# Last layer of a graph network: two products for three, one Newton run for two groups, a signal per gate, counts in bf16 halves

## The chip, the cores and the metric

One core of a Trainium2 chip. The metric is the device time of one execution in microseconds, the median of three runs. TensorE is PE, VectorE DVE, ScalarE ACT, GpSimd POOL, SyncE SP.

## What is computed

Four graph layers over 100,000 nodes of 128 features and 25,000 edges sorted by destination, each with a residual and a layer norm:

```python
x = _layernorm(x + L0(x)); x = _layernorm(x + L1(x)); x = _layernorm(x + L2(x))
x = _layernorm(x + L3(x, edge_type))            # L3, the last layer:
msg = h[src] @ W_msg.T + b_msg + edge_embed[clip(edge_type, 0, 8)]
m = segment_sum(msg, dst)                       # zero for a node without edges
gi, gh = m @ W_ih.T + b_ih, h @ W_hh.T + b_hh
r, z = sigmoid(gi_r + gh_r), sigmoid(gi_z + gh_z)
n = tanh(gi_n + r * gh_n)
h_new = (1 - z) * n + z * h                     # gated unit
```

W_msg is folded into W_ih (wcT), and the type's embedding with the bias into a 9 x 384 table (wcE). So a node needs the sum of its source rows and a count for each of nine edge types.

## The kernel before, in words

Nodes go in groups of 1024 (8 tiles of 128), edges in slots: slot p*200+t lies in partition p. The program runs one stage after another; each stage is a software pipeline in which every engine runs its own list of (lag, body) pairs, in the order written, and group g's body runs in iteration g + lag. Rings are four deep, or two where a body indexes `r % 2`. All order between engines is by semaphores: a body waits for `q.done(name, g)` or, for a transfer, `q.moved(name, g, r)`.

Stages: set-up; AB (all nodes through the dense parts of the first layers); L0, the slots of layer 0; C1; a short softmax over the edges (L985 to L1078); L1; C2; L2; C3; L3. C1, C2 and C3 are the last layer for *all* nodes as if they had no edges, 33, 32 and 33 groups: 1024 columns a step, gates from the node's own row only, result stored to the output. L3 is the last layer for the edge slots: 50 steps of 512 slots, the sums made by a scan along the slots, results scattered over the output rows of nodes that do have edges. While C1, C2 and C3 run, POOL gathers the source rows of the next slot stage (L541), 200 transfers for each.

**A dense step** (function `gated`, `slot` false). SP loads x (L373, free after y of four groups earlier) and stores the result (L379, lag 7), in this order. PE: output turn `ot` (lag 3, L1180, waits for the last product and for ACT's copy), three gates for each half of the group (lag 1, L1165, a half's banks free after its sigmoids and its gate product on DVE), then the turn `tr` of the next x (lag 0, L1180); both turns use PSUM banks 0 and 1, so `tr` waits until y has read the output turn. ACT: tanh (L1530, lag 2), the final scale and shift of eight tiles (`last_`, L1436, lag 5), sigmoids of each half (L1539, L1540), copy of the turned x (L1450). DVE: the blend in three products `w` (L941, L943, L945: xT - n, times z, plus n), y = turned blend + x (L935), the gate products `tn` (L953), statistics (L735) and aggregates (L744), and the inverse root by 13 small Newton instructions `nw` (L908 to L920, then L914) on 8 elements a partition, one group after another:

```python
(4, nw(0)), (2, w(0)), (4, nw(1)), (2, w(1)), (4, nw(2)), (2, w(2)), (4, nw(3)), (3, y),
(1, tn(0)), (4, nw(4)), (1, tn_in if slot else tn(1)), (4, nw(5)),
(3, bn), (4, nw(6, 7, 8, 9, 10, 11, 12)), (3, ag_stage(q, "ag2", "bn2", st2, mv2, n))
```

**A slot step** (`slot` true). SP loads x (L497, after y four groups earlier), the mask of the scan (L501) and the type counts (L506). PE turns the output, x and the source rows (four tiles each, L1180), then `slot_gates` makes nine products of 512 columns (L1165), for gate k: whT on x, wcT on the summed rows, wcE on the counts (9 rows, f32). All nine carry one signal, g0, and the first of them waits for both sigmoids and both gate products (L953, L959) of the group before. ACT and DVE do as in a dense step with half the columns; DVE also scans (L792); POOL scatters four tiles (L576).

**Around it.** The set-up on DVE makes wcE (L715) and splits three bias rows into bf16 parts (L717 to L719); SP moves the parts (L352), and after both DVE clears the whole buffer (L723). In the softmax part `counts` (L1045) makes the ten counts for each slot by ten scans (L1049); SP sends them to DRAM (`send`, L457, in the block at L474 to L484), waits, loads rkq, sends the take and keep rows and then loads the first group of L1 (L373).

Of the kernel before, what the change touches and what calls it, by code (L numbers as in the profile page):

```python
# [13 lines left out]
P = 128  # L14
# [88 lines left out]
def gnn_program(nc, x, src, dst, etype, w0, gamma0, beta0, w1, attn, gamma2, beta2, w_self, w_neigh, b2,  # L103
# [17 lines left out]
    with ctx:  # L121
# [11 lines left out]
        cnt_d = nc.dram_tensor("cnt_d", [CNT, NS], F32)  # L133
# [41 lines left out]
        wcE = sb("wcE", [TYPES, 3 * D])  # L175
# [6 lines left out]
        nwt, nwi = sb("nwt", [P, 2, W]), sb("nwi", [P, W], I32)  # L182
# [18 lines left out]
        def c(k, n=1):  # L201
# [7 lines left out]
            "ts sc wt vq wq bn3 ag3 fd nm3 hn yw x3 g0 g1 sg0 sg1 th ot tn w nw sdp").split()}  # L209
# [18 lines left out]
        CG = "tr ev g0 g1 sg0 sg1 th ot tn:2 w:3 y bn2 ag2 nw:13 apa"  # L228
# [13 lines left out]
        ph["L3"] = phase(GS, "tr ts ev sc g0 sg0 th ot tn:2 w:3 y bn2 ag2 nw:13 apa", "ldx ldm ldc sct:4")  # L242
# [39 lines left out]
        parts = flat(BUF[0:1, 44:49, :]).bitcast(BF16)[:, 0:9 * D].rearrange("p (k w d) -> p k w d", k=3, w=3)  # L282
        part_f = BUF[0:1, 49:52, :]
# [18 lines left out]
        c_chain = flat(BUF[0:CNT, 52:54, :])[:, 0:P + 1]  # L302
        ohP = flat(BUF[:, 80:96, :])[:, 0:CNT * T].rearrange("p (k t) -> p k t", k=CNT)
# [13 lines left out]
        def _(sp):  # L317
# [35 lines left out]
            sp.wait_ge(bounce, 80)  # L353
# [98 lines left out]
            def moved(n):  # L452

                sp.wait_ge(bounce, 80 + 16 * n)
# [28 lines left out]
            moved(15)  # L483
# [9 lines left out]
            def load(g, r):  # L493
# [8 lines left out]
                if q.old(g):  # L502
                    sp.wait_ge(*q.done("g0", g - R))
                    hold()
                own = cnt_d[:, g * 4 * D:(g + 1) * 4 * D] if isinstance(g, int) else cnt_d[:, DS(g * (4 * D), 4 * D)]
                sp.dma_start(flat(ring(16, r, 4))[0:CNT], own).then_inc(rg["ldc"][r], 16)  # L506
# [142 lines left out]
        def gated_rings(slot):  # L649

            if slot:
                return (lambda r: ring(48, r, 4), lambda r: ring(72, r % 2, 4), lambda r: ring(80, r % 2, 4),
                        lambda r: ring(96, r % 2, 4))
            return (lambda r: ring(64, r), lambda r: ring(112, r % 2), lambda r: ring(128, r % 2),
                    lambda r: ring(96, r % 2))
# [3 lines left out]
        def _(dve):  # L659
# [41 lines left out]
            step(v.tensor_tensor(c(BZ), c(BIH + 1), c(BHH + 1), ALU.add), "cen")  # L701
# [13 lines left out]
            do(v.tensor_copy(wcE[:, :], PS[0:TYPES, 1, 0:3 * D]))  # L715
# [5 lines left out]
            dve.wait_ge(bounce, 80)  # L721
# [178 lines left out]
            def newton(q, k, g, r, n):  # L900

                if k:
                    dve.wait_ge(*q.done("nw", g, k))
                else:
                    dve.wait_ge(*q.done("ag2", g))
                vv, tt, yy = nwt[:, 0, 0:n], nwt[:, 1, 0:n], rs2[:, r, 0:n]
                if k == 0:
                    ins = v.tensor_scalar(vv, mv2[:, r, 0:n, 1], EPS, None, ALU.add)  # L908
                elif k == 1:
                    ins = v.tensor_scalar(nwi[:, 0:n], vv.bitcast(I32), 1, None, ALU.logical_shift_right)  # L910
                elif k == 2:
                    ins = v.tensor_scalar(yy.bitcast(I32), nwi[:, 0:n], -1.0, MAGIC, ALU.mult, ALU.add)
                elif k == 12:
                    ins = v.scalar_tensor_tensor(nm2[:, r, 0:n], mv2[:, r, 0:n, 0], -1.0, yy, ALU.mult, ALU.mult)  # L914
# [6 lines left out]
                ins.then_inc(st["nw"], 1)  # L921

            def gated(name):
# [3 lines left out]
                halves = 1 if slot else 2  # L927
                XT, RN, Z, Y = gated_rings(slot)

                def y(g, r):  # L930
                    dve.wait_ge(*q.done("ot", g))
                    if q.old(g, 2):
                        dve.wait_ge(*q.done("apa", g - 2))
                    source = PS[:, 3, :].rearrange("p (t d) -> p t d", d=D) if slot else wide(0)
                    v.tensor_tensor(Y(r), source, ring(X_, r, n), ALU.add).then_inc(st["y"], 1)  # L935

                def w(k):
                    def f(g, r):
                        dve.wait_ge(*(q.done("w", g, k) if k else q.done("th", g)))
                        if k == 0:  # L940
                            ins = v.tensor_tensor(XT(r), XT(r), RN(r), ALU.subtract)  # L941
                        elif k == 1:
# [675 lines left out]
```

## Time and profile before

| what | us |
|---|---|
| median of three runs (4233.31 to 4240.58) | 4233.48 |
| the profiled execution, its own time | 4231.11 |
| its span, first to last instruction | 4229.0 |
| of it C1, C2 and C3, first load to last store (1617 to 1988, 2410 to 2771, 3210 to 3578) | 371, 361, 368 |
| L3 (3578 to the end) | 651 |
| mean granted clock of PE, as a share of the upper level | 0.826 |

In the rows below, a line of a timeline has the start, the time from there to the end, the engine, the line of the program, the operation, what it writes and reads, shape and type, and how many instructions are merged; in brackets how long the engine had been idle and what ended that. PE's f32 products have two records each. A table of busy times has for each stretch its length, the busy time and count of PE, its weight loads, DVE, ACT and POOL, the granted clock, the mean busy share of the 16 DMA engines and GB/s.

### The profile page before, as it was taken

What the parts mean: (1) busy time and instruction counts of PE and PEld (TensorE: products, weight loads), DVE (VectorE), ACT (ScalarE), POOL (GpSimd) and SP (SyncE); (2) the same over time, 40 slices, a digit from 0 to 9 for tenths busy, and PEclk for the clock granted to TensorE, in tenths of its full rate; (3) what the DMA queues carried; (4) which work ended last, traced back from release to release, by engine and by line L of the source; (5) the groups of instructions that cost most, each with busy time, mean ns of one, the idle gap of its engine ahead of it and who ended that gap; (6) DMA issues with size and microseconds to landing.
All of it is one profiled execution on the core that took longest, in us unless ns stands there. A gap on an engine that the chain in (4) does not pass through costs nothing.

```text
span 4229.0 us, 57379 instructions
## 1 busy us (share of the span) xinstructions
PE 2803.6 (66%) x10425; PEld 1568.9 (37%) x10425; DVE 3242.1 (77%) x14187; ACT 2535.5 (60%) x6095; POOL 2060.6 (49%) x1962
## 2 busy tenths in 40 slices
PE   3888888888855555774143277635555775888885
PEld 1444444444432322432143144334443433333332
DVE  5888888899878886998875299966665997566665
ACT  2999999999944444775032267756664775233332
POOL 2555555566614557750077777114447750133333
PEclk7988888999976667997566699966768998999997
DMA  1444445555544433542286345324333442122221
GB/s 57 166 159 164 163 160 181 189 186 198 175 136 124 135 116 103 153 145 78 83 261 210 102 128 161 111 100 133 118 118 106 151 144 99 48 67 67 60 65 41
DMA packets 236149, 545.26 MB, mean 129 GB/s; under 512 B 45857, under 2 KB 102894, under 8 KB 235986
## 3 DMA queue, kind: packets, MB, share of 16 engines
q1 hardware_dynamic: 174386, 418.89, 29.8%
q0 software_dynamic: 61600, 124.68, 10.0%
q8 instruction: 44, 0.72, 0.1%
q14 instruction: 119, 0.97, 0.1%
HBM read 289.21 MB, written 261.51 MB: 130 GB/s over the span
## 4 chain that ended last, share of the span: by engine, by line
PE 30%; ACT 24%; DVE 20%; issue 16%; POOL 6%; DMA 2%; DVEq 1%; SPq 0%; ACTq 0%; POOLq 0%
PE PS L1165 26%; DVE st L735 6%; POOL t L576 6%; ACT BUF L1458 5%; ACT BUF L1507 4%; ACT BUF L1436 4%; PE PS L1180 4%; ACT BUF L1500 4%; ACT BUF L1450 2%; DVE mv L744 2%; ACT BUF L1540 1%; DVE nwt L918 1%; DVE BUF L874 1%; DVE BUF L935 1%; DVE rs L920 1%
## 5 line engine op out<-in xcount | busy, mean ns | idle before, releaser
L576 POOL DMA_INDIRECT t<-BUF,sci x600 | 625.1, 1042 | 895.2 <-ACT BUF L1436 478.0
L1180 PE MATMUL PS<-ident,BUF 128*128 128x128 f32 x2952 | 439.2, 294 | 508.6 <-DMA BUF<-t 124.8
L1165 PE MATMUL PS<-BUF,whT 128*128 128x512 f32 x1476 | 725.9, 630 | 69.8 <-DVE BUF L959 61.8
L541 POOL DMA_INDIRECT S<-t,srci x600 | 584.4, 974 | 189.0 <-issue 181.7
L1165 PE MATMUL PS<-BUF,ident 128*128 128x512 f32 x884 | 530.8, 724 | 162.2 <-ACT BUF L1436 162.2
L735 DVE BATCH_NORM_STATS2 st<-BUF 128x6 f32<-128x128 f32 x2952 | 605.0, 277 | 23.7 <-DMA BUF<-in_x_dram 10.8
L1180 PEld LDWEIGHTS PS<-ident,BUF 128*128 128x128 f32 x2952 | 354.7, 150 | 707.5 <-issue 402.9
L1436 ACT ACTIVATE BUF<-BUF,nm,rs 128x128 f32<-128x128 f32 x984 | 394.6, 481 | 221.8 <-DVE nm L914 221.6
L1458 ACT ACTIVATE BUF<-BUF,nm,rs 128x128 f32<-128x128 f32 x1184 | 470.5, 484 | 12.2 <-DVE nm L757 12.2
L953 DVE SCALAR_TENSOR_TENSOR BUF<-PS,col,BUF 128x512 f32<-128x512 f32 x246 | 182.8, 745 | 383.4 <-ACT BUF L1540 383.4
L576 POOL DMA_INDIRECT out_dram<-BUF,sci x200 | 207.2, 1036 | 545.5 <-ACT BUF L1436 312.8
L1436 ACT ACTIVATE BUF<-PS,nm,rs 128x128 f32<-128x128 f32 x600 | 217.7, 471 | 378.1 <-DVE nm L757 233.7
L1165 PE MATMUL PS<-bias,ones 3*128 3x512 bf16 x492 | 223.0, 453 | 325.4 <-ACT BUF L1450 180.4
L591 POOL TENSOR_TENSOR BUF<-BUF,gam_b 128x1024 f32<-128x1024 f32 x98 | 230.1, 2348 | 413.3 <-ACT BUF L1458 413.2
L1165 PEld LDWEIGHTS PS<-BUF,whT 128*128 128x128 f32 x1476 | 276.0, 201 | 413.3 <-issue 403.6
L1450 ACT ACTIVATE BUF<-PS 128x1024 f32<-128x1024 f32 (+1 forms) x271 | 253.8, 937 | 277.8 <-PE PS L1180 274.9
L744 DVE BATCH_NORM_AGGREGATE mv<-st 128x2 f32<-128x6 f32 x4536 | 365.8, 153 | 59.2 <-DVE st L735 53.4
L1165 PE MATMUL PS<-wsc,BUF 128*128 128x128 f32 x1968 | 389.5, 340 | 0.0
L1539 ACT ACTIVATE BUF<-PS,col 128x512 f32<-128x512 f32 x246 | 166.8, 678 | 356.4 <-PE PS L1165 356.2
L1165 PEld LDWEIGHTS PS<-wsc,BUF 128*128 128x128 f32 x1968 | 320.1, 236 | 71.1 <-issue 71.1
L1507 ACT ACTIVATE BUF<-BUF,nm,rs 128x128 f32<-128x128 f32 x784 | 313.7, 513 | 0.9 <-DVE nm L757 0.9
L792 DVE TENSOR_TENSOR_SCAN BUF<-BUF,PS 128x1024 f32<-128x1024 f32 (+1 forms) x100 | 181.0, 1810 | 163.7 <-PE PS L1180 153.3
(207 smaller groups left out, 4790.3 us busy)
## 6 DMA issues: line engine op xcount, KB each, us to landing
t<-BUF SPq DMA_DIRECT2D x97, 520.0 KB
BUF<-in_x_dram SPq DMA_DIRECT2D x97, 512.0 KB, 4.4
t<-BUF SPq DMA_DIRECT2D x97, 512.0 KB, 3.0
BUF<-t SPq DMA_DIRECT2D x97, 512.0 KB, 4.6
out_dram<-BUF SPq DMA_DIRECT2D x97, 512.0 KB
BUF<-xs SPq DMA_DIRECT2D x75, 512.0 KB, 4.9
xs<-BUF SPq DMA_DIRECT2D x75, 512.0 KB
BUF<-keep_d SPq DMA_DIRECT2D x50, 512.0 KB, 5.9
```

The lines of the kernel that those rows point to most:

```text
L541: g_.indirect_dma_start(out=S[:, t, 0:width], out_offset=None, in_=table[:, :], in_offset=bass.IndirectOffsetOnAxis(ap=index[:, t:t + 1], ...
L576: g_.indirect_dma_start(out=table[:, :], out_offset=bass.IndirectOffsetOnAxis(ap=sci[:, g * n + j:g * n + j + 1], axis=0), in_=rows(r)[:, ...
L591: g_.tensor_tensor(row, row, gam_b[:, :].unsqueeze(1).to_broadcast([P, W, D]), ALU.mult)\
L735: ins = v.bn_stats(stats[:, j, :], src_[:, j, :])
L744: ins = v.bn_aggr(mv[:, r, j, :], stats[:, j, :])
L953: v.scalar_tensor_tensor(a, PS[:, 6 if slot else 4 + 3 * h, :], c(BHH + 2), a, ALU.add, ALU.mult)\
L1165: return te.matmul(o, a, b, start=start, stop=stop)
L1180: ins = te.transpose(o[:, j, :], source[:, j, :], ident[:, :])
L1436: ins = s.activation((rows or (lambda r: ring(O_, r, n)))(r)[:, j, :], source(r)[:, j, :], ACT.Identity, bias=nm2[:, r, j:j + 1], scale=rs ...
L1450: s.activation(dest(r), source, ACT.Copy).then_inc(st[name], 1)
L1458: ins = s.activation(dest[:, j, :], source[:, j, :], ACT.Identity, bias=nm1[:, r, j:j + 1], scale=rs1[:, r, j:j + 1])
L1507: ins = s.activation(ring(A3_, r)[:, j, :], ring(A3_, r)[:, j, :], ACT.Identity, bias=nm2[:, r, j:j + 1], scale=rs2[:, r, j:j + 1])
```

## The change

The blend h + y becomes 2h + (1 - z)(n - h): the z sigmoid is taken of the negated argument, the first product is n - xT, the third goes, and y adds twice x. Newton runs in every second step for two groups, the final scale and shift runs in place at lag 6 and waits for the pair, and y writes the ring that is stored. In the slot stage each gate has a signal and waits of its own, and the type product is one bf16 product of 54 rows: the f32 table in three bf16 parts, each with the high and the low half of the counts. Set-up and `counts` make these parts; six transfers bring each of them to its place.

```diff
-        cnt_d = nc.dram_tensor("cnt_d", [CNT, NS], F32)
+        cnt_d = nc.dram_tensor("cnt_d", [6 * TYPES, NS], BF16)
-        wcE = sb("wcE", [TYPES, 3 * D])
+        wcE6 = sb("wcE6", [6 * TYPES, 3 * D], BF16)
...
             for k in range(3):
                 sp.dma_start(bias3[k:k + 1, :, :], parts[:, k, :, :]).then_inc(bounce, 16)
-            sp.wait_ge(bounce, 80)
+                for h in range(2):
+                    a = (2 * k + h) * TYPES
+                    sp.dma_start(wcE6[a:a + TYPES, :], wcE_p[:, k, :]).then_inc(bounce, 16)
+            sp.wait_ge(bounce, 176)
...
-            send(cnt_d[:, :].rearrange("k (p t) -> p k t", p=P), cntP)
+            for k in range(6):
+                send(cnt_d[k * TYPES:(k + 1) * TYPES, :].rearrange("k (p t) -> p k t", p=P), cntL if k % 2 else cntH)
             send(seqp(seq3_d), rkP)
             send(seqp(keep2_d), keep2P)
-            moved(12)
+            moved(17)
...
-                    lambda r: ring(96, r % 2))
+                    lambda r: ring(O_, r))
...
-            step(v.tensor_tensor(c(BZ), c(BIH + 1), c(BHH + 1), ALU.add), "cen")
+            do(v.tensor_tensor(c(BZ), c(BIH + 1), c(BHH + 1), ALU.add))
+            step(v.tensor_scalar(c(BZ), c(BZ), -1.0, None, ALU.mult), "cen")
...
-            do(v.tensor_copy(wcE[:, :], PS[0:TYPES, 1, 0:3 * D]))
+            do(v.tensor_copy(wcE_f, PS[0:TYPES, 1, 0:3 * D]))
+            for k in range(3):
+                do(v.tensor_copy(wcE_p[:, k, :], wcE_f))
+                do(v.tensor_copy(wcE_g, wcE_p[:, k, :]))
+                do(v.tensor_tensor(wcE_f, wcE_f, wcE_g, ALU.subtract))
...
             def newton(q, k, g, r, n):
+                two = r % 2 == 1
+                a, b = (r - 1, r + 1) if two else (r, r + 1)
+                by = 2 if two else 1
...
                 def y(g, r):
                     dve.wait_ge(*q.done("ot", g))
-                    if q.old(g, 2):
-                        dve.wait_ge(*q.done("apa", g - 2))
+                    if q.old(g):
+                        dve.wait_ge(*q.moved("sct" if slot else "sto", g - R, r))
-                    v.tensor_tensor(Y(r), source, ring(X_, r, n), ALU.add).then_inc(st["y"], 1)
+                    v.scalar_tensor_tensor(Y(r), ring(X_, r, n), 2.0, source, ALU.mult, ALU.add).then_inc(st["y"], 1)
...
                         if k == 0:
-                            ins = v.tensor_tensor(XT(r), XT(r), RN(r), ALU.subtract)
+                            dve.wait_ge(*q.done("th", g))
+                            ins = v.tensor_tensor(XT(r), RN(r), XT(r), ALU.subtract)
-                        else:
-                            ins = v.tensor_tensor(XT(r), XT(r), RN(r), ALU.add)
...
                     def f(g, r):
-                        for k in ks:
+                        if r % 2 == 1 or (isinstance(g, int) and g == q.steps - 1):
+                            for k in ks:
+                                newton(q, k, g, r, n)
...
+                if slot:
+                    pipeline(dve, q.steps, [
+                        (2, w(0)), (4, nw(0)), (2, w(1)), (4, nw(1)),
+                        (0, scan_stage(q, 64, ("g3", 2), lambda r: PS[:, 1, :], n=4, keep=112)), (4, nw(2)),
+                        (3, y), (4, nw(3)), (3, bn), (4, nw(4, 5)), (1, tn(0)), (4, nw(6, 7)), (1, tn_in),
+                        (4, nw(8, 9, 10, 11, 12)), (3, ag)])
+                else:
+                    pipeline(dve, q.steps, [
+                        (2, w(0)), (4, nw(0)), (2, w(1)), (4, nw(1)), (3, y), (4, nw(2)), (1, tn(0)), (4, nw(3)),
+                        (1, tn(1)), (4, nw(4, 5, 6, 7, 8)), (3, bn), (4, nw(9, 10, 11, 12)), (3, ag)])
...
                 do(ins)
+                do(v.tensor_copy(cntH, cntP[:, 0:TYPES, :]))
+                do(v.tensor_tensor(cntL, cntP[:, 0:TYPES, :], cntH, ALU.subtract))
...
+                def slot_gate(name, k, bank, own, messages, freed):
+                    def f(g, r):
+                        pe.wait_ge(*q.done("ev", g))
+                        if messages:
+                            pe.wait_ge(*q.done("sc", g))
+                            pe.wait_ge(*q.moved("ldc", g, r))
+                        if q.old(g, 1):
+                            pe.wait_ge(*freed(g - 1))
...
+                        (1, slot_gate("g0", 0, 4, True, True, lambda g: q.done("sg0", g))),
+                        (1, slot_gate("g2", 2, 6, True, False, lambda g: q.done("tn", g, 1))),
+                        (1, slot_gate("g1", 1, 5, True, True, lambda g: q.done("sg1", g))),
+                        (1, slot_gate("g3", 2, 7, False, True, lambda g: q.done("tn", g)))])
...
-                last_ = apply_stage(q, Y, 0, n, stored=not slot, scatters=slot, after="nw")
+                def last_(g, r):
+                    if r % 2 == 0 and not (isinstance(g, int) and g == q.steps - 1):
+                        act.wait_ge(*q.done("nw", g + 1))
+                    else:
+                        act.wait_ge(*q.done("nw", g))
+                    for j in range(n):
+                        ins = s.activation(Y(r)[:, j, :], Y(r)[:, j, :], ACT.Identity, bias=nm2[:, r, j:j + 1],
+                                           scale=rs2[:, r, j:j + 1])
+                    ins.then_inc(st["apa"], 1)
-                        (2, th), (5, last_),
+                        (2, th), (6, last_),
```

## Rows read from the trace of the kernel before

**Rows 1.** The page: busy time of the engines, and the chain by engine.
```profile
PE 2803.6 (66%) x10425; PEld 1568.9 (37%) x10425; DVE 3242.1 (77%) x14187; ACT 2535.5 (60%) x6095; POOL 2060.6 (49%) x1962
PE 30%; ACT 24%; DVE 20%; issue 16%; POOL 6%; DMA 2%; DVEq 1%; SPq 0%; ACTq 0%; POOLq 0%
```

**Rows 2.** Timeline, DVE in one step in the middle of C1.
```profile
1809.03 1.21 DVE L941 TENSOR_TENSOR BUF<-BUF 128x1024 f32<-128x1024 f32 x1
1810.17 0.20 DVE L910 TENSOR_SCALAR nwi<-nwt 128x8 int32<-128x8 int32 x1
...
1816.94 0.15 DVE L916 TENSOR_TENSOR nwt<-rs 128x8 f32<-128x8 f32 x1
...
1818.13 0.17 DVE L914 SCALAR_TENSOR_TENSOR nm<-mv,rs 128x8 f32<-128x8 f32 x1
...
1819.07 1.23 DVE L941 TENSOR_TENSOR BUF<-BUF 128x1024 f32<-128x1024 f32 x1
```

**Rows 3.** Table of busy times, 20 us in C1 and 40 us in L3.
```profile
1817.00:1837.00 20.00, 14.67 (x59) 7.76 (x58) 19.50 (x72) 15.07 (x29) 15.12 (x17) 1.00 0.51 158
...
3820.00:3860.00 40.00, 35.74 (x100) 13.89 (x98) 26.60 (x93) 13.06 (x26) 14.86 (x15) 1.00 0.19 60
```

**Rows 4.** Timeline, one early step of C1, PE and DVE.
```profile
1643.58 5.32 PE L1165 MATMUL PS<-BUF,whT 128*128 128x512 f32 x12
...
1648.74 1.04 PE L1180 MATMUL PS<-ident,BUF 128*128 128x128 f32 x8
...
1650.24 0.75 DVE L953 SCALAR_TENSOR_TENSOR BUF<-PS,col,BUF 128x512 f32<-128x512 f32 x1 [1.07 <-ACT BUF L1540]
...
1651.26 1.07 PE L1180 MATMUL PS<-ident,BUF 128*128 128x128 f32 x8 [1.49 <-ACT BUF L1450]
1652.16 5.32 PE L1165 MATMUL PS<-BUF,whT 128*128 128x512 f32 x12
```

**Rows 5.** Timeline, PE in one step of L3, from gates to gates.
```profile
3852.44 1.10 PE L1165 MATMUL PS<-BUF,whT 128*128 128x512 f32 x2 [1.50 <-DVE BUF L959]
...
3853.37 1.02 PE L1165 MATMUL PS<-BUF,wcT 128*128 128x512 f32 x2
...
3854.32 1.12 PE L1165 MATMUL PS<-BUF,wcE 9*128 9x512 f32 x2
...
3861.30 1.18 PE L1180 MATMUL PS<-ident,BUF 128*128 128x128 f32 x8
...
3864.41 1.10 PE L1165 MATMUL PS<-BUF,whT 128*128 128x512 f32 x2 [1.49 <-DVE BUF L959]
```

**Rows 6.** DVE by line in L0: count, then ns shortest/median/longest.
```profile
L808 DVE SCALAR_TENSOR_TENSOR BUF<-PS,BUF x25: 1198/1200/1225, 1214.2 to 1566.4; 128x1024 f32<-128x1024 f32 x25
```

**Rows 7.** Timeline, PE in AB, a bf16 product and what follows it.
```profile
500.50 0.38 PE L1165 MATMUL PS<-bias,ones 3*128 3x512 bf16 x1
500.81 1.98 PE L1165 MATMUL PS<-BUF,ident 128*128 128x512 f32 x4
```

**Rows 8.** Transfers to landing: L497's loads of 256 KB, then AB's stores of 512 KB (median).
```profile
DMA to landing us min/median/max: 2.7/2.8/5.7
...
t<-BUF SPq DMA_DIRECT2D x97, 512.0 KB, 3.0
```

**Rows 9.** Timeline of the set-up: DVE's bias parts, SP's three transfers of them.
```profile
36.27 0.35 DVE L717 CAST BUF<-BUF 1x384 bf16<-1x384 f32 x1
...
37.62 0.35 DVE L717 CAST BUF<-BUF 1x384 bf16<-1x384 f32 x1
...
40.60 1.89 SPq L352 DMA_DIRECT2D bias<-BUF  x3
```

**Rows 10.** DMA queue from 2077 to 2083.2 us (packets, MB, busy share); then SP's timeline.
```profile
q1 hardware_dynamic: 1584, 1.23, 61.6%
...
2083.18 0.30 SPq L457 DMA_DIRECT2D rkq<-seq_d  x1
...
2096.34 0.34 SPq L373 DMA_DIRECT2D BUF<-xs  x1
```

More of the change, by code:

```diff
@@ L502, in load @@
                 if q.old(g):
-                    sp.wait_ge(*q.done("g0", g - R))
+                    sp.wait_ge(*q.done("g3", g - R))
                     hold()
                 own = cnt_d[:, g * 4 * D:(g + 1) * 4 * D] if isinstance(g, int) else cnt_d[:, DS(g * (4 * D), 4 * D)]
-                sp.dma_start(flat(ring(16, r, 4))[0:CNT], own).then_inc(rg["ldc"][r], 16)
+                sp.dma_start(flat(ring(16, r, 4))[0:6 * TYPES].bitcast(BF16)[:, 0:4 * D], own).then_inc(rg["ldc"][r], 16)
             pipeline(sp, q.steps, [(0, load)])
@@ L900, in newton @@
             def newton(q, k, g, r, n):
+                two = r % 2 == 1
+                a, b = (r - 1, r + 1) if two else (r, r + 1)
+                by = 2 if two else 1
+                first = g - 1 if two else g
                 if k:
[L903 removed]
+                    dve.wait_ge(*q.done("nw", first, by * k))
                 else:
                     dve.wait_ge(*q.done("ag2", g))
[L906 removed]
+                if k == 2 and q.old(g):
+                    dve.wait_ge(*q.done("apa", g - R))
+                vv, tt, ii = nwt[:, 0, 0:by, 0:n], nwt[:, 1, 0:by, 0:n], nwi[:, 0:by, 0:n]
+                yy = rs2[:, a:b, 0:n]
                 if k == 0:
[L908 removed]
+                    ins = v.tensor_scalar(vv, mv2[:, a:b, 0:n, 1], EPS, None, ALU.add)
                 elif k == 1:
[L910 removed]
+                    ins = v.tensor_scalar(ii, vv.bitcast(I32), 1, None, ALU.logical_shift_right)
                 elif k == 2:
[L912 removed]
+                    ins = v.tensor_scalar(yy.bitcast(I32), ii, -1.0, MAGIC, ALU.mult, ALU.add)
                 elif k == 12:
[L914 removed]
+                    ins = v.scalar_tensor_tensor(nm2[:, a:b, 0:n], mv2[:, a:b, 0:n, 0], -1.0, yy, ALU.mult, ALU.mult)
                 elif k % 3 == 0:
@@ L951, in f @@
                         dve.wait_ge(*q.done(f"sg{h}", g))
+                        if slot:
+                            dve.wait_ge(*q.done("g2", g))
                         a = flat(RN(r))[:, 512 * h:512 * (h + 1)]
@@ L958, in tn_in @@
                     dve.wait_ge(*q.done("tn", g, 1))
+                    dve.wait_ge(*q.done("g3", g))
                     v.tensor_tensor(flat(RN(r)), flat(RN(r)), PS[:, 7, :], ALU.add).then_inc(st["tn"], 1)
@@ L1325, in gated @@
-                if slot:
-                    unrolled(q.steps, [(3, ot), (0, slot_turns), (0, slot_rows(q, 1, 4)), (1, slot_gates)])
+                def slot_gate(name, k, bank, own, messages, freed):
[6 more added lines that the diff above has]
+                            pe.wait_ge(*freed(g - 1))
+                        a = slice(k * D, (k + 1) * D)
+                        if own:
+                            ins = mm(PS[:, bank, :], whT[:, a], flat(XT(r)), True, not messages)
+                        if messages:
+                            mm(PS[:, bank, :], wcT[:, a], flat(ring(64, r % 2, 4)), not own, False)
+                            ins = mm(PS[:, bank, :], wcE6[:, a], flat(ring(16, r, 4))[0:6 * TYPES].bitcast(BF16)[:, 0:4 * D], False, True)
+                        ins.then_inc(st[name], 1)
+                    return f
@@ new lines, in sg, with slot_reset, slot_update @@
+                    return f
+                def slot_reset(g, r):
+                    act.wait_ge(*q.done("g0", g))
+                    if q.old(g, 2):
+                        act.wait_ge(*q.done("w", g - 2))
+                    s.activation(flat(RN(r)), PS[:, 4, :], ACT.Sigmoid, bias=c(BR)).then_inc(st["sg0"], 1)
+                def slot_update(g, r):
+                    act.wait_ge(*q.done("g1", g))
+                    s.activation(flat(Z(r)), PS[:, 5, :], ACT.Sigmoid, bias=c(BZ), scale=-1.0).then_inc(st["sg1"], 1)
```

64 lines of the change are left out of this document (26 added, 38 removed).

## Prediction

> **What bounds the kernel now.** I read the page first: the span, each engine's busy share and the chain that ended last. No engine is busy for more than 77%, and the chain is split between PE, ACT and DVE [rows 1]; the share is a mean over stages with different limits, so the last layer has to be read stage by stage. It runs in two forms. Three dense stages (C1, C2, C3: 33, 32 and 33 steps of 1024 nodes) end at L379; one slot stage (L3, 50 steps of 512 edge slots) ends the program.
>
> Next the timeline of DVE in the middle of C1. From one L941 to the next 10.04 us pass (1809.03 to 1819.07): three products, the sum y, two gate products, eight statistics, eight aggregates and 13 small Newton instructions, of which seven run one behind the other, 0.20 us apart (1816.94 to 1818.13), and six between the large ones [rows 2]. By the table of busy times DVE works 19.50 us in 20, ACT 15.07 and PE 14.67 [rows 3]: a dense step is bound by DVE.
>
> The same stage before Newton starts, two steps after its beginning, shows what comes next. Gates follow gates after 8.58 us: the 12 gate records take 5.16, the turn of the next x and ACT's copy of it 2.52 until the output turn may start, that turn 0.90 [rows 4]. That is PE with its wait for ACT.
>
> The slot stage is another case. Steps are 11.97 us apart. The 18 records of nine products take 8.86 us (3852.44 to 3861.30); the twelve turns take 1.6 more; then PE idles 1.5 us for L959, since all three gates share one signal and no product of the next group may start before both sigmoids and both products on DVE are done [rows 5].
>
> **The change part by part.** *Third product (L945).* It goes. A product of this form holds DVE for 1.14 us, start to start (1809.03 to 1810.17 [rows 2]). y becomes a scalar_tensor_tensor with one PSUM input; this form and size took 1.20 us in L0 [rows 6], as much as a plain product with its 1.21 [rows 2]: nothing.
>
> *Newton for two groups.* The 13 instructions cost 7 x 0.20 us and six of about 0.1 between the large ones: 1.9 us per step. They now run in every second step on twice the elements, 16 a partition; 0.15 to 0.20 us for eight [rows 2] is not the data. In the new dense order four stand alone (0.4), five and four follow each other (9 x 0.20): 2.2 us per pair of steps, 1.1 per step, 0.8 saved. DVE's sum becomes 10.04 - 1.14 - 0.8 = 8.1 us, below PE's 8.58. But the order decides. I count from the start of a group's gates. The second sigmoid ends at about 6.6, so the second gate product ends at 7.4 whatever DVE saved (L953 starts at 1650.24, 6.66 after the gates [rows 4]). In a step without Newton the statistics and aggregates end near 9.7, and y, after two products, near 5 of the next cycle: the turn of x, due at 5.16, doesn't wait. In a step with Newton 1.0 us of it stands before the statistics and 0.8 behind; the next L941 starts at 11.3 instead of 9.7, y ends near 6.2 of the next cycle, and the turn, which overwrites the bank that y reads, is 1.04 late. So steps alternate 8.58 and 9.62, mean 9.10. The first gate distances of a stage are at 8.58 already; 27 steps gain 0.91 and two, in which Newton only starts, 2.5 together, and with a slightly shorter end a stage gains 28.5. Three stages: **-85 us**. Ends: if PE's 8.58 held throughout, 84 steps gain 0.52 more (-129); if every step were 9.62, -41.
>
> *ACT applies in place, one step later (lag 6).* Same eight instructions; a group waits for its pair. ACT works about 7.5 us of a dense step [rows 3], so the later place hides it.
>
> *Ring of y.* y now writes the ring that is stored, so it waits for the store of the group four earlier, where ACT waited before. Behind y on DVE stands the rest of the step; behind it on SP stands the next load. I price this at nothing, as a store needs less time than it has: see the second rival.
>
> *Gates of the slot stage.* Nine fp32 products (0.93, 0.95 and, by the sum, 1.07 us start to start [rows 5]) become six of them and three bf16 products over 54 rows. A bf16 product of 512 columns took 0.31 us start to start at the upper of the two clock levels [rows 7]; that one has 3 rows, and the fp32 products with 9 rows and with 128 last alike [rows 5]. Gates: 6 x 0.95 + 3 x 0.31 = 6.63. With a signal per gate each bank's next product waits for its own reader only, which is done most of a step earlier; the 1.5 us idle goes. PE: 6.63 + about 1.5 of turns = 8.13. DVE, busy for 8.0 us of 11.97 [rows 3], loses 0.6 and half of 1.9; ACT is near 4, POOL near 4.5 [rows 3]. What is late next is the x load: it waits for y, which ends about 5.2 us (5.6 with Newton) after the gates, plus 0.27 until SP issues it and 2.8 until it lands [rows 8]: 8.3 to 8.7, when PE wants it at about 8.65. I take 8.25 per step: 49 distances x (11.97 - 8.25) = **-182 us**. Ends: 7.6 (gate records 0.43 apart, as in the dense stage [rows 4]) to 9.35 (landing 5.5, near the longest of before): -214 to -128.
>
> *Set-up.* Nine small DVE instructions, three rounds of 1.35 us (L717 at 36.27 and 37.62), are 4.0 us, six more transfers on SP, 0.63 us each, 3.8 [rows 9], a negation 0.2. Nothing hides them: the memset of the whole buffer waits for both. **+8**, from +4 (if the transfers pass beside one another) to +10.
>
> *Counts between C1 and L1.* Two more DVE passes over 1800 elements, at most 2.0 us each by a product's rate (1024 in 1.14): I take 3.3 us on the softmax chain. One store of 1 MB becomes six with 6912 packets of 400 bytes in place of 1280 of 800. The transfers of that stretch took 38.6 ns each per engine (0.616 x 16 x 6.2 us / 1584): 16.7 us instead of 3.1. SP's wait before the load of rkq moves from 2083.18 to about 2100; what follows it on SP, the take and keep stores and the first load of L1 (2096.34 now), can't begin earlier: that load comes some 7 us later [rows 10]. **+7**, from +3 to +23 if a smaller packet costs twice as much.
>
> By the Trainium skill ("DMA: Bandwidth & Descriptors", Specifications) a transfer under 512 bytes makes the engine read, modify and write; by that rule the upper end would hold, and the sum would be 16 us higher. No large transfer of this trace has packets that small.
>
> **Sum.** On the profiled execution: 4231.1 - 85 - 182 + 8 + 7 = 3979.1. That execution is 2.4 under the median of 4233.5, so **3981 us**.
>
> **The rivals.** (1) *The x load lands late in the slot stage*, after 4.5 us, between the median of 2.8 and the longest of 5.7 [rows 8]. Half of what exceeds 3 shows, because only the steps with Newton have no room: 8.9 per step, 3981 + 49 x 0.65 = 4013. For it: the load is due within 0.1 us of its landing; against: the DMA engines are four fifths idle there [rows 3].
>
> (2) *The store ring closes (slower).* SP issues the load of group g+7 after y(g+3), the store of g behind it, and y(g+4) waits for that store's landing. This is a loop of one step: y 1.22, to the load's issue 0.27, to the store's 0.6, the landing, 0.1: landing + 2.2 us. It binds from a landing of 6.9. At 7.5 a step takes 9.7 (4031). It decides the sign at 9.8: 84 steps x 2.9 = 244 eat the rest of the gain; at 10.5 a step takes 12.7 and the kernel 3981 + 302 = 4283. Against it: stores of this size landed in 3.0 in the first stage [rows 8], though this one follows a load and shares with gathers.
>
> (3) *DVE's order costs nothing*: 8.58 throughout, 3981 - 44 = 3937. For it: the early steps; against: y cannot end before 6.2 in every second step.
>
> (4) *The change doesn't shorten the type product*: switching to bf16 costs what it saves, 0.95 stays, 10.05 per step, 4069. Against: rows 7.
>
> (5) *Small packets cost double*: 77 ns instead of 38.6, 33 us of stores before rkq's load: 3997. For it: nothing here; against: a packet's 38.6 ns is the mean over 800-byte and smaller ones alike [rows 10].
>
> **How the numbers follow.** Forecast 58%; rivals (1) 14%, (2) 10% (3% beyond the point where the sign turns), (3) 8%, (4) 4%, (5) 6%. The range 3935 to 4040 takes in (1), (3), (5), the mild half of (2) and the ends of the terms, and leaves out some 15%. About 0.2% (8 us) is what a measurement can tell: faster 0.96, same 0.01, slower 0.03.
>
> **What would show it.** Gates in C1 alternating 8.6 and 9.6 us apart, with PE's turn waiting for y in every second; no L379 store among y's releasers; slot steps at 8.1 to 8.4 with no idle for L959 and short waits for the x load; a type product of 0.3 us; the first load of L1 some 7 us later relative to the end of C1. Slot steps near 10, dense steps over 9.7, or DVE idle before y on a store make the forecast wrong.

## The result and the profile after

The changed kernel takes **4082.98 us** (median; 4076.67 to 4088.41), 0.9641 of the time before (95% interval 0.9621 to 0.966). It is faster, as forecast, but 102 us short of the forecast of 3981 and outside the range of 3935 to 4040. The profiled execution took 4078.84 us, its span is 4077.0: 152.0 less than before.

The page's busy times and chain by engine, which answer to rows 1:

```profile
PE 2694.8 (66%) x10275; PEld 1558.5 (38%) x10275; DVE 3009.5 (74%) x13102; ACT 2530.2 (62%) x6095; POOL 2071.8 (51%) x1962
PE 13%; ACT 6%; DVE 5%; issue 4%; DMA 2%; POOL 1%; DVEq 0%; ACTq 0%; SPq 0%; POOLq 0%
```

DVE has lost 233 us of work and PE 109, and the chain could be followed back over a third of the span only; what happened has to be read by stage. I cut both traces at SP's first load of each stage, as in these rows of after:

```profile
72.45 0.85 SPq L380 DMA_DIRECT2D BUF<-in_x_dram  x2
...
1294.33 0.35 SPq L380 DMA_DIRECT2D BUF<-xs  x1
```

AB lies between these two. The last column is the forecast's term.

| stage, us | before | after | difference | forecast |
|---|---|---|---|---|
| set-up | 63.1 | 72.5 | +9.3 | +8 |
| AB | 1137.5 | 1221.9 | **+84.4** | 0 |
| L0 and L1 | 730.9 | 732.1 | +1.2 | 0 |
| C1 with softmax | 479.1 | 469.4 | -9.7 | C1 to C3 -85, counts +7 |
| C2 | 361.0 | 352.1 | -8.9 | |
| L2 | 438.5 | 418.4 | **-20.1** | 0 |
| C3 | 367.5 | 356.6 | -10.9 | |
| L3 | 651.4 | 454.0 | -197.4 | -182 |

Three things differ: AB lost 84 us that no edit there explains, the dense stages gained some 33 instead of 85, and L2, also untouched, gained 20.

**AB.** The timeline of DVE in AB of after:

```profile
667.36 0.64 DVE L757 BATCH_NORM_AGGREGATE mv<-st 128x2 f32<-128x6 f32 x8
673.86 0.20 DVE L764 RECIPROCAL rs<-sd 128x8 f32<-128x8 f32 x1 [5.85 <-issue]
```

Its table of waits for DVE from 120 to 1130 us (total, times, longest), then the instruction queue of that stretch (packets, MB, share):

```profile
DVE rs L764 <- issue: 76.0, 19, 5.9
```
```profile
q14 instruction: 107, 0.88, 0.3%
```

L764 is the first instruction of DVE's loop over AB. Ahead of it DVE stands for about 4 us, 5.85 here, with nothing to wait for that the profile shows ("issue"); 19 times in the window, 76 us. The instruction queue moves 107 transfers of 8 KB there; before it moved 15 in the same window and had no such idle time. In L2 it is the other way round. The kernel before has in its waits from 2850 to 3150

```profile
DVE rs L751 <- issue: 16.1, 3, 6.3
```

and after has none. DVE's loops in AB and L2 are the same in both kernels, 303 and 325 instructions; only their places differ. Counted in the built program, AB's loop begins ten instructions later, because the set-up has ten more, and L2's 58 earlier.

**The dense stages.** PE's timeline in one pair of steps of C1 of after, then its waits for y from 1740 to 2040 us:

```profile
1899.58 5.32 PE L1196 MATMUL PS<-BUF,whT 128*128 128x512 f32 x12
1906.56 1.09 PE L1211 MATMUL PS<-ident,BUF 128*128 128x128 f32 x8 [1.66 <-DVE BUF L954]
1908.77 1.97 PE L1211 MATMUL PS<-ident,BUF 128*128 128x128 f32 x8 [1.12 <-ACT BUF L1488]
1910.52 7.42 PE L1196 MATMUL PS<-BUF,whT 128*128 128x512 f32 x12
```
```profile
PE PS L1211 <- DVE BUF L954: 18.4, 12, 1.7
```

The turn waits for y (L954) as forecast, but for 1.66 us, and then PE works more slowly: the output turn takes 1.97 instead of 1.09, the next 12 gate records 7.42 instead of 5.32 [rows 4]. The busy-time table shows the granted clock (third figure from the end), for 240 us of C1 and 40 of L3 in after, then for 240 us of C1 in the kernel before:

```profile
1775.00:2015.00 240.00, 190.74 (x680) 104.14 (x679) 195.50 (x665) 182.76 (x342) 155.88 (x152) 0.94 0.51 148
3820.00:3860.00 40.00, 39.44 (x134) 17.63 (x134) 31.97 (x99) 20.68 (x42) 19.64 (x20) 1.00 0.35 102
```
```profile
1680.00:1920.00 240.00, 182.01 (x659) 98.60 (x658) 228.01 (x822) 176.27 (x324) 148.11 (x153) 0.94 0.49 147
```

In C1 of after it is 0.94 as a mean: part of the time PE works at the lower level (1.2 GHz), in the steps above behind idle of 1.66 and 1.12 us with one short turn between. That is not new. Rows 3 show 20 us of before at 1.00, but over 240 us before has 0.94 as well, and PE's turn waits for y there too, 21 times between 1660 and 1960 us and for up to 2.3 us. DVE is no longer the bound: 195.50 us of 240, against 228.01.

Why y is late stands in DVE's timeline of that step:

```profile
1898.66 0.18 DVE L940 SCALAR_TENSOR_TENSOR rs<-nwt,rs 128x16 f32<-128x16 f32 x1
1898.94 0.17 DVE L936 TENSOR_TENSOR nwt<-rs 128x16 f32<-128x16 f32 x1
...
1905.29 1.22 DVE L954 SCALAR_TENSOR_TENSOR BUF<-BUF,PS 128x1024 f32<-128x1024 f32 x1
```

The paired small instructions follow each other 0.28 us apart; those before took 0.20 [rows 2]. y itself takes 1.22, as forecast.

**L3.** The line from 3820 us in the table above answers to rows 3: PE is busy for 39.44 us of 40, against 35.74. In the timeline (compare rows 5):

```profile
3842.74 1.02 PE L1196 MATMUL PS<-BUF,whT 128*128 128x512 f32 x2
...
3844.55 0.39 PE L1196 MATMUL PS<-BUF,wcE 54*128 54x512 bf16 x1
3844.87 1.98 PE L1196 MATMUL PS<-BUF,whT 128*128 128x512 f32 x4
...
3849.33 1.09 PE L1211 MATMUL PS<-ident,BUF 128*128 128x128 f32 x8
...
3850.70 1.02 PE L1196 MATMUL PS<-BUF,whT 128*128 128x512 f32 x2
```

Gates take 6.59 us (3842.74 to 3849.33), the type product holds PE for 0.32 (3844.55 to 3844.87), the step is 7.96, and the 1.5 us of idle [rows 5] are gone. Every other step is longer, by up to 0.9 us, with PE waiting for the x load (0.7 us at most by its table of waits), so the mean is 8.13.

### The profile page after: what moved, and what is told of

Same layout as the page of the kernel before. It is cut to its first block and busy times, and to the rows that moved or that the text cites. A ratio compares the mean times of both kernels' runs of the same rounds, so it can differ in the third digit from the quotient of the medians.

```text
span 4077.0 us, 56400 instructions
## 1 busy us (share of the span) xinstructions
PE 2694.8 (66%) x10275; PEld 1558.5 (38%) x10275; DVE 3009.5 (74%) x13102; ACT 2530.2 (62%) x6095; POOL 2071.8 (51%) x1962
## 3 DMA queue, kind: packets, MB, share of 16 engines
q14 instruction: 203, 1.66, 0.1%
## 5 line engine op out<-in xcount | busy, mean ns | idle before, releaser
L1196 PE MATMUL PS<-BUF,whT 128*128 128x512 f32 x1476 | 713.4, 627 | 7.8 <-ACT BUF L1488 7.8
L549 POOL DMA_INDIRECT S<-t,srci x600 | 604.8, 1008 | 188.9 <-issue 177.9
L1196 PE MATMUL PS<-wsc,BUF 128*128 128x128 f32 x1968 | 400.4, 348 | 0.0
L584 POOL DMA_INDIRECT out_dram<-BUF,sci x200 | 196.9, 984 | 340.2 <-ACT BUF L1488 145.7
L1196 PEld LDWEIGHTS PS<-wsc,BUF 128*128 128x128 f32 x1968 | 330.1, 244 | 74.1 <-issue 74.1
L1196 PEld LDWEIGHTS PS<-BUF,ident 128*128 128x128 f32 x884 | 174.4, 223 | 344.5 <-issue 344.5
```

Of the source, the lines that this page charges most:

```text
L549: g_.indirect_dma_start(out=S[:, t, 0:width], out_offset=None, in_=table[:, :], in_offset=bass.IndirectOffsetOnAxis(ap=index[:, t:t + 1], ...
L584: g_.indirect_dma_start(out=table[:, :], out_offset=bass.IndirectOffsetOnAxis(ap=sci[:, g * n + j:g * n + j + 1], axis=0), in_=rows(r)[:, ...
L1196: return te.matmul(o, a, b, start=start, stop=stop)
```

## The experiments

Two theories had to be tested for AB (place of the code, or data), and one with rivals for each part of the change. "Place" edits put instructions that only count a semaphore ahead of DVE's first wait, where DVE is idle anyway:

```diff
+            for _ in range(10):
+                hold()
             dve.wait_ge(loaded, 16 * 28)
```

### Place: e1, e2, e3, e9, e10

> The kernel before, with ten DVE instructions that only count a semaphore put ahead of DVE's first wait, where DVE has nothing to do until the first transfers land. Theory P (place): AB takes 84 us longer in the changed kernel because its set-up puts ten more instructions ahead of DVE's loop in AB, and the loop's code, at its new place, is fetched again in every pass (the trace of after has some 6 us of idle DVE ahead of the loop's first instruction, 20 times, and 203 transfers on the instruction queue instead of 119). Then this kernel, which has no other edit, shows the same: AB about 1220 us instead of 1137.5, and L2, whose loop has such idle time three times in the kernel before, about 20 us shorter; 4233 + 84 - 20 = about 4297. Rival theory D (data): AB is longer because of what the change does with memory or transfers (new addresses in the set-up, the buffers' layout, the clock). Then nothing changes here: AB 1137, total 4233.

> The changed kernel with 95 such counting instructions of DVE at the same place, and nothing else. Theory P: AB's loop comes to a place where it is not fetched again, and L2's loop stays at a good one: AB 1137 instead of 1222, L2 about 418 as in after, total 4083 - 84 = about 3999, and no idle time of 5 to 6 us ahead of the loop's first instruction in AB. Rival theory D: AB 1222, total 4083.

> The changed kernel with 60 such instructions in place of 95. Theory P with blocks of 128 instructions (8 KB, the size of a transfer on the instruction queue): 60 is enough to bring AB's loop past the end of the bad stretch, but L2's loop now lies in its own: AB 1137, L2 438 (as in before) instead of 418, total 4083 - 84 + 20 = about 4019. If any shift of the code is good, or if the blocks are of another size, L2 or AB differ from this: both short would give 3999, AB long 4083 or 4103. Theory D: 4083.

> The changed kernel with 128 counting instructions of DVE ahead of its first wait. Theory P says that a loop's place counts by its position within blocks of 128 instructions: a shift by a whole block leaves everything as in after, AB 1222 to 1230, L2 418 to 421, 203 transfers on the instruction queue, total 4083. Rival: any large shift, or the delay or the counting itself, is what helped in e2 and e3; then AB is near 1143 and the total near 3995.

> The kernel before with 63 such instructions and nothing else. From the good and the bad places of the runs so far, theory P puts both loops in a good place: AB 1138 as before, L2 420 instead of 438.5, some 104 transfers on the instruction queue instead of 119, total 4233 - 18 = about 4215. The place of the blocks' edges is inferred from those runs, and in e1 it was off for L2; if it is wrong here, L2 stays at 438 (4233) or AB goes to 1225 (4300).

| kernel | median, us | ratio to before | AB | L2 | instruction transfers |
|---|---|---|---|---|---|
| before | 4233.4 | | 1137.5 | 438.5 | 119 |
| e1, before + 10 | 4317.8 | 1.0195 (1.0178 to 1.0212) | 1229.8 | 437.1 | 219 |
| e10, before + 63 | 4208.6 | 0.9956 (0.9939 to 0.9973) | 1145.0 | 419.5 | 105 |
| after | 4083.0 | 0.9641 (0.9621 to 0.966) | 1221.9 | 418.4 | 203 |
| e2, after + 95 | 3993.2 | 0.9433 (0.9417 to 0.9448) | 1143.0 | 418.3 | 104 |
| e3, after + 60 | 4005.8 | 0.946 (0.9444 to 0.9476) | 1138.9 | 440.5 | 119 |
| e9, after + 128 | 4080.7 | 0.964 (0.9621 to 0.9658) | 1230.7 | 418.6 | 204 |

The waits of DVE in AB (120 to 1130 us) of e1 and the longest of e2, then in L2 of e3:

```profile
DVE rs L753 <- issue: 75.5, 19, 5.1
```
```profile
DVE rs L766 <- ACT sd L1462: 43.6, 45, 3.1
```
```profile
DVE rs L766 <- issue: 15.5, 3, 6.2
```

Ten instructions that do nothing cost the kernel before some 83 us (ratio 1.0195), and 95 give after 90 back. The transfer counts add up as well: about 104 with both loops in a good place, 15 more with L2's in a bad one, some 100 more with AB's: five transfers for each pass, since the idle time comes 3 times in L2 and 20 times over the whole of AB. A shift by 128 changes nothing, one by 60 moves L2 alone, and 128 instructions are one transfer of 8 KB. So the place within blocks of 128 decides, and theory D falls. One expectation missed: L2 in e1 stayed long, so an edge of a block was put a little wrong there; with e1 counted, e10's shift was chosen rightly. That a loop which touches one block too many is fetched again in each pass is the reading that fits all the places; the buffer behind it was not measured by itself.

### The dense order: e4, e5

```diff
-(3, y), (4, nw(2)), (1, tn(0)), (4, nw(3)), (1, tn(1)), (4, nw(4, 5, 6, 7, 8)), (3, bn), (4, nw(9, 10, 11, 12)), (3, ag)
+(3, y), (4, nw(2)), (3, bn), (4, nw(3)), (1, tn(0)), (4, nw(4, 5)), (1, tn(1)), (4, nw(6, 7, 8, 9, 10, 11, 12)), (3, ag)
```

> The changed kernel with the eight statistics of a dense step moved on DVE from behind the second gate product to right behind y, and the pairs' small instructions moved behind the gate products; the number of instructions is the same. Theory O (order): in after, y ends late in every second step because DVE's statistics and small instructions stand ahead of the next step's first product; the turn of x waits for y, and PE, after that idle, works at the lower clock for a while, which makes the step 10.0 instead of 8.58. With the statistics early (they fit while DVE would wait for the second sigmoid) the turn doesn't wait: steps of 8.6 to 8.8 in C1 to C3, granted clock 1.00 there, each dense stage about 55 us less over C1 and 40 to 45 in the others, 84 x 1.3 = 110 to 130 in all, total about 3960 to 3975. Rival theory C (clock): the idle time of PE while ACT copies x lowers the clock by itself; then the steps stay near 10, and the total is within 20 us of 4083.

Measured 3972.2, 0.9381 (0.9366 to 0.9397): C1, C2 and C3 are 35, 39 and 36 us shorter than in after, 111 in all (C1 was expected to gain 55), with AB still in its bad place (1229.6). PE's timeline, its wait for y from 1745 to 2010 us, and 40 us of the busy-time table:

```profile
1844.97 5.32 PE L1196 MATMUL PS<-BUF,whT 128*128 128x512 f32 x12
...
1852.56 1.09 PE L1211 MATMUL PS<-ident,BUF 128*128 128x128 f32 x8 [1.40 <-ACT BUF L1488]
1853.49 5.32 PE L1196 MATMUL PS<-BUF,whT 128*128 128x512 f32 x12
1859.20 1.09 PE L1211 MATMUL PS<-ident,BUF 128*128 128x128 f32 x8 [0.39 <-DVE BUF L954]
...
1862.33 5.32 PE L1196 MATMUL PS<-BUF,whT 128*128 128x512 f32 x12
```
```profile
PE PS L1211 <- DVE BUF L954: 3.5, 10, 0.4
```
```profile
1820.00:1860.00 40.00, 33.79 (x129) 18.01 (x128) 36.88 (x127) 35.37 (x68) 31.16 (x30) 1.00 0.51 157
```

Gates come 8.52 and 8.84 us apart, where the step shown of after took 10.94. The turn waits for y for 0.4 us at most (1.7 in after), every 12 gate records take 5.32, and the granted clock is 1.00. PE still idles 1.1 to 1.4 us for ACT's copy in every step, so that wait alone doesn't lower the clock: theory C falls, O holds.

The second edit on the same point:

```diff
-                    dve.wait_ge(*q.done("nw", first, by * k))
+                    dve.wait_ge(*q.done("nw", first, k))
...
-                ins.then_inc(st["nw"], by)
+                ins.then_inc(st["nw"], 14 if two and k == 12 else 1)
```

> The kernel of e2 (the changed one with DVE's loops in a good place), with the semaphore of the small root instructions counted up by one at each (the last of a pair by 14) instead of by two. In e2 these instructions follow each other 0.28 us apart, against 0.20 in the kernel before. Theory S: the step of two can't stand in an instruction that also waits, so each wait is an instruction of its own, worth 0.08 us; counted by one, they come 0.20 us apart again, y ends some 0.7 us earlier in every second step, and the steps alternate 8.6 and 9.6 as forecast: 0.8 us less per step than the 9.95 of after, C1, C2 and C3 20 to 25 us shorter each, total 3993 - 65 = about 3930. Rival theory E: 0.28 us is what an operation on 16 elements of two groups takes; then the spacing stays and the total is 3993. Rival theory W: the spacing shrinks, but y is still late by a microsecond, PE's clock still falls after that wait, and the step stays near 9.9: 3980.

Measured 3945.0, 0.9318 (0.9291 to 0.9344), 48 us under e2; C1 to C3 are 39 us shorter together (1128.1 against 1167.1), L3 5. DVE, then PE, in one pair of steps:

```profile
1783.51 0.17 DVE L940 SCALAR_TENSOR_TENSOR nwt<-nwt 128x16 f32<-128x16 f32 x1
1783.71 0.17 DVE L942 SCALAR_TENSOR_TENSOR rs<-nwt,rs 128x16 f32<-128x16 f32 x1
```
```profile
1791.20 1.09 PE L1213 MATMUL PS<-ident,BUF 128*128 128x128 f32 x8 [1.18 <-DVE BUF L956]
1793.40 1.97 PE L1213 MATMUL PS<-ident,BUF 128*128 128x128 f32 x8 [1.11 <-ACT BUF L1490]
1795.16 6.03 PE L1198 MATMUL PS<-BUF,whT 128*128 128x512 f32 x12
```

On 16 elements, too, they now come 0.20 us apart, so E falls. In the built program a small instruction that counts by two has its wait in a semaphore instruction of its own ahead of it (DVE runs 867 more semaphore instructions in e2's trace than in e5's); 0.08 us each is what that costs. By the Trainium skill ("Trainium Kernel Development and Optimization", Key Constraints) semaphores of compute engines are counted by 1; here two works, and its price is this 0.08. The rest lies between S and W: the wait for y shrinks from 1.66 to about 1.1, as the forecast had it, and the clock still falls behind it in some steps, as here (1.97 and 6.03). From 1837 to 1877 us, where the granted clock of e5 is 1.00, the steps are those of the forecast, 9.54 and 8.52 (forecast 9.62 and 8.58):

```profile
1842.03 5.32 PE L1198 MATMUL PS<-BUF,whT 128*128 128x512 f32 x12
...
1851.57 5.32 PE L1198 MATMUL PS<-BUF,whT 128*128 128x512 f32 x12
...
1860.09 5.32 PE L1198 MATMUL PS<-BUF,whT 128*128 128x512 f32 x12
```

### Roots and the third product: e8, e11

e8 runs the 13 small instructions for each group in every step (`two = False`, each body without its test, `last_` waiting for its own group). e11 adds to e8

```diff
+                        else:
+                            dve.wait_ge(*q.done("w", g, 2))
+                            ins = v.tensor_tensor(RN(r), RN(r), Z(r), ALU.mult)
```

as a third `w` behind the two. In both, DVE's loops lie in a good place.

> The changed kernel with inverse roots for each group by itself, 13 small instructions in every step as before (DVE's loops in a good place), the rest as in after. Theory O: pairing as such is worth little in this order, since what counts is when y ends: with 13 instructions 0.20 us apart in every step y is late by half as much in each; C1, C2 and C3 last as long as in e2 or up to 20 us less each, total 3935 to 3995. Rival: DVE's work is the bound, and pairing is what saved time: then each of them is as long as before less what the removed product saved, some 20 us longer than in e2, total 4050.

> The kernel of e8 (roots for each group alone, DVE's loops in a good place) with a third product on DVE behind the two of each step, of the same form and size, on data that nobody reads afterwards; the output turn waits for it as it did before the change. Theory: the removed product is worth its own 1.14 us in a dense step, since DVE's order sets when y ends: steps of about 9.0 become 10.1, C1 to C3 30 to 36 us longer each, L3 up to 20 us longer, total 3925 + 110 = about 4035. Rival: the steps of e8 are bound by PE and ACT, and the product has room; then the total stays below 3960.

e8 took 3925.3, 0.9273 (0.9245 to 0.9301), 10 us below the range expected: C1 to C3 together 1106.1, which is 61 less than with pairs (e2) and still 22 less than with pairs that count by one (e5). The pairing, as written, costs time: 39 of the 61 us through its counting by two (e5), 22 by itself. Two turns in a row of e8 show why:

```profile
1781.16 1.09 PE L1212 MATMUL PS<-ident,BUF 128*128 128x128 f32 x8 [0.72 <-DVE BUF L956]
...
1789.97 1.09 PE L1212 MATMUL PS<-ident,BUF 128*128 128x128 f32 x8 [0.36 <-DVE BUF L956]
```

y is late a little in every step instead of much in every second, and over some 220 us in the middle of C1 the granted clock is 0.99, against 0.93 in e2.

e11 took 4030.9, 0.9527 (0.9512 to 0.9542), 106 more than e8: 94.5 in C1 to C3 (0.96 us for each of 98 steps) and 11 in L3. So removing the product is what gained in the dense stages. The parts close: C1 to C3 take 1201.0 us in e10, the kernel before with both loops in a good place, and 1200.6 in e11, the changed kernel with the third product and without the pairing. Without the product it is 94.5 less, and then with the pairs 61 more.

### The slot stage: e6, e7

e6 puts the product of 9 fp32 rows back, and with it `cnt_d` in fp32, its one store and `wcE` without parts; signals stay. e7 keeps bf16 and puts all products of a group behind one signal:

```diff
+                    if q.old(g, 1):
+                        pe.wait_ge(*q.done("sg0", g - 1))
+                        pe.wait_ge(*q.done("sg1", g - 1))
+                        pe.wait_ge(*q.done("tn", g - 1, 1))
+                        pe.wait_ge(*q.done("tn", g - 1))
...
+                    ins.then_inc(st["g3"], 1)
```

> The changed kernel with the type product in fp32 as before (9 rows, counts stored as fp32 in one transfer, no bf16 parts in the set-up), the signals per gate kept. Slot stage: theory A (both parts count): three products of 0.95 us in place of three of 0.31 make the step 8.15 + 1.9 = about 10.05, L3 454 + 93 = 547. Rival: the load of x, for which PE waits in every second step, is what sets the step; then longer products fill that wait and L3 grows by less than 40. Elsewhere: set-up 8 us shorter, the stretch between C1 and L1 3 us shorter, and by theory P AB at 1137 again, because the nine set-up instructions of the parts are gone and DVE's loop lies one instruction from where it lay before: total 4083 + 93 - 11 - 84 = about 4081; without theory P 4165.

> The kernel of e2 with one signal for the three gates of the slot stage, as before: no product of a group starts before all four banks of the group before are read, and both sigmoids and the gate products wait for the last product; the bf16 product is kept. Theory A: PE idles 1.5 us per step as it did before: 8.15 + 1.5 = about 9.65 per step, L3 454 + 73 = 527, total 3993 + 73 = 4066. Rival: the bf16 product alone made the gain, because the wait for the readers had slack; then L3 stays below 475 and the total below 4015.

e6 took 4083.0, 0.9637 (0.9608 to 0.9667); L3 560.0 (+106), AB 1139.6, set-up 63.2. e7 took 4061.7, 0.9591 (0.9559 to 0.9623); L3 522.1 (+68). In L3, the busy-time table and PE's timeline of e6, then PE's timeline of e7:

```profile
3790.00:3830.00 40.00, 40.00 (x117) 16.11 (x116) 25.37 (x80) 16.04 (x33) 15.71 (x16) 1.00 0.26 78
```
```profile
3801.73 1.12 PE L1186 MATMUL PS<-BUF,wcE 9*128 9x512 f32 x2
3802.78 1.98 PE L1186 MATMUL PS<-BUF,whT 128*128 128x512 f32 x4
```
```profile
3806.87 1.10 PE L1198 MATMUL PS<-BUF,whT 128*128 128x512 f32 x2 [1.34 <-DVE BUF L983]
```

In e6 PE is never idle and a type product holds it for 1.05 us (3801.73 to 3802.78) instead of 0.32; in e7 the idle time for the gate product is back. Either rival would have left L3 nearly alone. Each taken out by itself, the two parts make 174 of the 197 us; the removed product makes 11 of the rest (e11), and the last 12 were not tried by themselves.

### All findings together: e12

> The three findings together: the changed kernel with the statistics early (e4), the roots counted by one (e5) and DVE's loops in a good place (e2). If the parts add: AB 1143, C1 432, C2 311, C3 318, L2 419, L3 449, total about 3877. In the dense stages steps of 8.58 us (PE with its wait for ACT) throughout, granted clock 1.00. If the early order already hides what counting by one saves, the dense stages stay as in e4 and the total is 3888.

3863.1 us, 0.9128 (0.9113 to 0.9143): 220 us under the changed kernel, 370 under the one before. C1, C2 and C3 take 430.0, 308.0 and 314.2, AB 1146.3, L2 421.4. The parts add, and counting by one shows even behind the early order (15 us in the dense stages against e4). PE's gates in C1, 8.51 us apart, and the busy-time table with the granted clock:

```profile
1785.92 5.32 PE L1198 MATMUL PS<-BUF,whT 128*128 128x512 f32 x12
...
1794.43 5.32 PE L1198 MATMUL PS<-BUF,whT 128*128 128x512 f32 x12
```
```profile
1700.00:1740.00 40.00, 34.42 (x133) 18.89 (x133) 37.37 (x130) 35.42 (x67) 30.86 (x31) 1.00 0.54 170
```

## Why the prediction was wrong, step by step

**Everything outside the last layer: 0. Wrong, and most of the miss.** Of the 100 us between forecast and profiled execution, AB and L2 together make 64 and the dense stages 52; the slot stage gives 15 back. The set-up was priced by its own +8 alone. That its ten more DVE instructions move AB's loop was not thought of; that move costs 84 us, and the shift of L2's loop gives 20 back. e1 and e2 show the first in both directions, e3 the second. The row that could have warned was in the trace of before: three idle times of up to 6.3 us marked "issue" ahead of L2's loop. On equal ground, both loops in a good place, the change takes 4208.6 (e10) to 3993.2 (e2), 215 us; the forecast was 252.

**Dense stages: -85. Mechanism right, size wrong: about -33.** (C2 and C3 as in the table, C1's 9.7 plus the 3.5 of the counts below; e9, e3 and e2, the same code at other places, give 38 to 44.) Steps do alternate, with the turn waiting for y in those behind Newton. The terms that failed: "0.20 us" for a paired small instruction was 0.28, because of its counting by two; nine of them stand ahead of the next product, 0.7 us more, and the turn started 6.98 us after the gates instead of 6.2, 1.82 late instead of 1.04 (1.66 of it idle). And PE was priced at the upper clock throughout, while that wait next to the one for ACT lets it fall to the lower level for part of the next gates: over 25 steps of C1 the mean was 9.83 us instead of 9.10, above the 9.7 that the prediction named as a sign of being wrong. The step before was misread the same way, from a stretch at clock 1.00: over 25 steps it was 10.26, not 10.04, so that a step gained 0.43 us. (The 0.91 per step of the forecast is also 0.03 less than its own 10.04 and 9.10 give, some 2 us in all.) "0.8 saved" by pairing was a loss: e8 without pairs is 68 us faster than e2. Where nothing but the order counts, in e5 at clock 1.00, steps are as forecast. Rival (3) falls in this order; e12 reaches its 8.5 us with another.

**Third product.** Right: forecast 1.14 us per step at DVE, 0.96 of it in the time (e11). y as one instruction cost nothing, 1.22 us.

**ACT in place, ring of y.** Right. In C1 DVE's waits name only ACT's sigmoids (43.6 us in 50) and its own statistics, no store (in C2 one, once, for 0.2 us); the stores landed in 5.0 us (median), below the 6.9 from which the ring would bind. Rival (2) falls.

**Slot stage: -182.** Right; measured -197, of which 49 steps make 188. Gates 6.59 (forecast 6.63), type product 0.32 (0.31), step 8.13 (8.25). Of rival (1) a small part came: up to 0.9 us in every other step. Rival (4) falls with the row of 0.32.

**Set-up: +8.** Right, 9.3. The nine instructions take 4.0 us and SP's transfers 4.6 more. The set-up in DVE's timeline of after, then in SP's:

```profile
36.88 0.35 DVE L726 CAST BUF<-BUF 9x384 bf16<-9x384 f32 x1
...
40.92 0.35 DVE L730 CAST BUF<-BUF 1x384 bf16<-1x384 f32 x1
```
```profile
45.26 0.65 SPq L356 DMA_DIRECT2D bias<-BUF  x1
...
50.26 1.46 SPq L359 DMA_DIRECT2D wcE<-BUF  x2
```

**Counts: +7.** Measured 3.5 (from the load of the sequences to L1's first load: 36.9 us before, 40.4 after). Here the transfers, then the table of the queue from 2162.1 to 2178.1 us:

```profile
2162.13 8.79 SPq L464 DMA_DIRECT2D cnt_d<-BUF  x6
...
2178.07 0.30 SPq L464 DMA_DIRECT2D rkq<-seq_d  x1
2178.54 0.33 SPq L464 DMA_DIRECT2D take_d<-BUF  x1
```
```profile
q1 hardware_dynamic: 7296, 2.97, 101.9%
```

The two DVE passes cost 3.2 us, 3.3 expected. From the store of the counts to rkq's load SP takes 15.9 us, 10.4 more than before (5.5), where 13.6 more were expected. So SP issues that load (2178.07) just before DVE's last row is ready and its store goes out (2178.54); SP's part is hidden, by half a microsecond, and only the passes show. The term that was too large is the price of the stores. A packet took 35.8 ns of an engine (1.019 x 16 x 16 us / 7296), against 38.6 for those of 800 bytes. By the Trainium skill ("DMA: Bandwidth & Descriptors", Specifications) the engine reads, modifies and writes for a transfer under 512 bytes, which so stays below line rate. The trace agrees in that 400-byte packets moved half as many bytes in nearly the same time; that a packet takes twice as long, as rival (5) had it, is not stated there and is not seen here.

**Chances.** Faster was right. No rival and no end of the range had room for what happened in AB: that code which isn't touched could change the time of the whole by 2%.

## What to carry to other kernels

Before comparing two builds, look in the trace for idle time marked "issue" ahead of a loop's first instruction and at the count on the instruction queue: if they differ, a loop may have come to another place, and a few idle instructions ahead of it can move the time by 2%, as here. Where a small instruction lies in a chain, let its semaphore count by one. And a batch that halves the work but puts all of it into every second step can lose to the even form, when a wait in that step is what lets PE's clock fall: move work that nobody waits for behind what PE waits for.

## What the runs showed of the hardware that was not expected

- A DVE loop of 303 or 325 instructions costs 4 to 7 us more per pass at some places of the code (79 to 92 us for 20 passes of AB, 19 to 22 for three of L2), with five more 8 KB transfers on the instruction queue each time; a shift by 128 instructions changes nothing (e9). The loops of 240 instructions and fewer never showed it.
- A small DVE instruction that waits and counts by two follows the one before after 0.28 us, one that counts by one after 0.20 (e2, e5).
- PE's granted clock stayed at 1.00 with 1.1 to 1.4 us of idle in each step of about 8.5 us (e4, e12). Where an idle time of 1.2 to 1.7 us came one short turn ahead of one of 1.1 to 1.2, it fell in many steps, but not in all (after, 0.94 over 240 us; e5, 0.93 to 1.00 over 40).
- Stores in packets of 400 bytes took nearly as long per packet as those of 800: 35.8 and 38.6 ns, so half the bytes in the same time.
